# Grouped attention: a third query buffer, max units ahead of the turn, a new order of steps, and the last group's chunk sums on VectorE

## What was changed

The change gives `q_op` three buffers and fills group g + 2 once the scores of group g are done. The turn of the maxima (`T`) moves from the end of a group's steps into its fourteenth string; the eight max units behind it (`AHEAD`) belong to the group after, so eight units are done ahead of group 0. All engines' orders are new lists. The second weight `wffn` shares its place with query buffers, is loaded when group 13's scores are done, scaled on VectorE and split by ScalarE and GpSimd. In the last group, VectorE alone adds chunks 0 to 12, and the totals of chunks 13 to 15 read `probs` itself.

```diff
+QBUFS = 3
...
-LAST_ON_DVE = (1, 3, 4)
-STEPS = ("wwtuusssuusu", "suwuusussuwtu", "suuswuussu", "suwsuussu",
-         "swsususu", "suswsusuu", "ssuswuus", "susuwusuus",
-         "suswsusuu", "ssutusuus", "suswsuusu", "ssuwuuss",
-         "suutwsuussu", "suwussusuu", "stussusuu", "swsssT")
+STEPS = ("uusussuwusu", "ssuuswsu", "suussust", "susuussuwu",
+         "suussuwusu", "susutsusuu", "ssuwwusuus", "suswwwuss",
+         "suuuswwussu", "suutsussuu", "suwsususu", "sutsussuu",
+         "suswususu", "suwwTsussuu", "sustsusuu", "ssusws")
 PV_LAG = 4
 TOTAL_LAG = 2
-LAST_STEPS = ("ssssww", "ssssww", "sssst", "sssstww",
-              "ssssw", "ssssw", "ssssw", "sssstw",
-              "ssssw", "ssssw", "sssswt", "ssssw",
-              "ssssw", "ssssww", "sssswt", "ssssww")
+AHEAD = "".join(STEPS).partition("T")[2].count("u")
+LAST_STEPS = ("ssssww", "sssstw", "sssstw", "ssssw",
+              "ssssw", "ssssw", "ssssw", "ssssw",
+              "ssssw", "ssssw", "ssssww", "ssssw",
+              "ssssw", "ssssw", "ssssw", "ssssw")
+LAST_END = 12
+LAST_TOTALS = KC - LAST_END
...
+REDUCE_STEPS = ("rrrrrrrrrrrrrrrrrrrrrrrrrSrrrrIr"
+                "DrrrrOrrrrrrrrrrrrrrrrrrrrrrNLrr"
+                "rrrrrr")
+EXP_STEPS = ("eeeeeeeeeeeeeeeeeeeeeekeeeeeeeeo"
+                "eeeeeeeeeeeeeeeeeeeeeeeneeeeeeee"
+                "eee")
+SCALE_AT = 5
...
-        wffn = sb("wffn", [P, KE, E])
+        scale_b = sb("scale_b", [P, E])
...
-        q_op = sb("q_op", [AROWS, 2, HG, QB], F32R)
+        q_op = [sb("q_op0", [AROWS, HG, QB], F32R)]
+        with ExitStack() as scope:
+            wffn = scope.enter_context(nc.sbuf_tensor("wffn", [P, KE, E], F32))
+        q_op += [sb(f"q_op{b}", [AROWS, HG, QB], F32R) for b in range(1, QBUFS)]
...
+            if g < NG - 1:
+                wait(eng, added, g * ADDS + adds_through(c))
+            elif c <= LAST_END:
+                wait(eng, last_added, max(c, 1))
...
-            sp.dma_start(wffn[:], w_ffn_t.rearrange("(k p) n -> p k n", p=P)).then_inc(e_loaded, 16)
...
             sp.wait_ge(lo_taken, 2 * UT)
-            fill(0, 0)
-            fill_max(0, 0)
-            sp.wait_ge(hi_taken, 2 * TILES)
-            sp.wait_ge(lo_taken, 2 * TILES)
-            for g in range(1, NG):
-                wait(sp, qk_done, HG * KC * (g - 1))
-                fill(g, g % 2)
-                fill_max(g, g % 2)
+            for g in range(QBUFS - 1):
+                fill(g, g)
+            for g in range(NG):
+                fill_max(g, g % QBUFS)
+                ahead = g + QBUFS - 1
+                wait(sp, qk_done, HG * KC * g)
+                if ahead < NG:
+                    if ahead == QBUFS - 1:
+                        sp.wait_ge(hi_taken, 2 * TILES)
+                        sp.wait_ge(lo_taken, 2 * TILES)
+                    fill(ahead, ahead % QBUFS)
+                elif ahead == NG:
+                    sp.dma_start(wffn[:], w_ffn_t.rearrange("(k p) n -> p k n", p=P)).then_inc(wffn_loaded, 16)
...
-            pool.wait_ge(e_loaded, 48)
-            for k in range(KE):
-                nc.gpsimd.tensor_tensor(wffn[:, k, :], wffn[:, k, :], scale_b[:], ALU.mult).then_inc(scaled, 1)
...
+            for g in range(NG - 1):
+                for i, (start, end) in enumerate(zip(SUM_STARTS, SUM_ENDS)):
+                    at = chunk_sum[:, (g * SUMS + i) % 2, :]
+                    for k in range(start + 1, end + 1):
+                        if k == start + 1:
+                            wait(pool, den_done, g * SUMS + i - 1)
+                        else:
+                            pool.wait_ge(added, g * ADDS + adds_through(k - 1))
+                        pool.wait_ge(exp_done, HG * (g * KC + k + 1))
+                        nc.gpsimd.tensor_tensor(at, probs[:, start % PRING, :] if k == start + 1 else at,
+                                                probs[:, k % PRING, :], ALU.add).then_inc(added, 1)
+            pool.wait_ge(wffn_split, 1)
+            pool.wait_ge(pv_done, NG * KC - TAIL)
+            for c in range(KC - PRING, KC - TAIL):
+                wait_added(pool, NG - 1, c)
+            pool.wait_ge(last_added, LAST_END)
+            nc.gpsimd.tensor_tensor(wffn_lo[:], wffn[:], wffn_hi[:].bitcast(F32), ALU.subtract).then_inc(wffn_split, 1)
...
+            for n in range(0, HG * KC, 2):
+                c, h = divmod(n, HG)
+                if n == 3 * HG:
+                    take(NG - 2)
+                if n == 7 * HG:
+                    round_att(NG - 2)
+                if n == SCALE_AT * HG:
+                    act.wait_ge(scaled, 1)
+                    split_hi(wffn_hi[:], wffn[:], wffn_split)
+                if h == 0:
+                    wait_slot(NG - 1, c)
+                act.wait_ge(qk_done, HG * KC * (NG - 1) + n + 2)
+                nc.scalar.activation(probs[:, c % PRING, h * QB:(h + 2) * QB], wide_room(n // 2),
+                                     ACT.Exp, scale=SCALE).then_inc(exp_done, 2)
...
+            for m in range(AHEAD):
+                reduce_unit(*max_at(m))
+            m = AHEAD
             for g in range(NG - 1):
-                for k in range(UNITS):
-                    if g > 0 and k == SPREAD_AT:
+                for what in REDUCE_STEPS:
+                    if what == "r":
+                        if m < (NG - 1) * UNITS:
+                            reduce_unit(*max_at(m))
+                        m += 1
+                    elif what == "N":
+                        negate(g + 1)
+                    elif what == "L":
+                        negate_lo(g + 1)
...
+            dve.wait_ge(wffn_loaded, 16)
+            dve.wait_ge(e_loaded, 32)
+            nc.vector.tensor_tensor(wffn[:], wffn[:], scale_b[:].unsqueeze(1).to_broadcast([P, KE, E]),
+                                    ALU.mult).then_inc(scaled, 1)
+            at = chunk_sum[:, (NG - 1) * SUMS % 2, :]
+            for k in range(1, LAST_END + 1):
+                if k == 1:
+                    dve.wait_ge(den_done, (NG - 1) * SUMS - 1)
+                else:
+                    dve.wait_ge(last_added, k - 1)
+                if k == 3:
+                    spread(NG - 2)
+                    invert(NG - 2)
+                    divide(NG - 2)
+                if k == 8:
+                    finish_lo(NG - 2)
+                dve.wait_ge(exp_done, HG * ((NG - 1) * KC + k + 1))
+                nc.vector.tensor_tensor(at, probs[:, 0, :] if k == 1 else at, probs[:, k % PRING, :],
+                                        ALU.add).then_inc(last_added, 1)
...
+            def total_of(chunk, first, last):
+                for h in range(HG):
+                    mm = nc.tensor.matmul(den_ps[h * D:(h + 1) * D, :], ones[:], chunk[:, h * QB:(h + 1) * QB],
+                                          start=first, stop=last)
+                mm.then_inc(den_done, 1)
...
+            def last_total(c):
+                if c > LAST_END:
+                    if c == LAST_END + 1:
+                        pe.wait_ge(att_ready, 2 * (NG - 1))
+                    total_of(probs[:, c % PRING, :], c == LAST_END + 1, False)
+                elif c == LAST_END:
+                    wait_added(pe, NG - 1, LAST_END)
+                    total_of(chunk_sum[:, (NG - 1) * SUMS % 2, :], False, True)
...
-            pe.wait_ge(m_filled, 32)
+            for m in range(AHEAD):
+                max_unit(*max_at(m))
+            sums, totals, m = -PV_LAG, -TOTAL_LAG, AHEAD
...
                     elif what == "u":
-                        max_unit(g + 1, unit)
-                        unit += 1
+                        if m < (NG - 1) * UNITS:
+                            max_unit(*max_at(m))
+                        m += 1
                     elif what == "T":
                         turn_max(g + 1)
-            for n in range(sums, NG * KC):
-                weighted_sum(n // KC, n % KC)
-            for n in range(totals, NG * SUMS):
-                total(n // SUMS, n % SUMS)
+            for c in range(LAST_END + 1, KC):
+                if c >= sums - (NG - 1) * KC:
+                    weighted_sum(NG - 1, c)
+                last_total(c)
+            last_total(LAST_END)
```

More of the change, by code:

```diff
@@ L53 @@
 SUM_STARTS = [0] + [end + 1 for end in SUM_ENDS[:-1]]
-LAST_ON_DVE = (1, 3, 4)
-STEPS = ("wwtuusssuusu", "suwuusussuwtu", "suuswuussu", "suwsuussu",
-         "swsususu", "suswsusuu", "ssuswuus", "susuwusuus",
-         "suswsusuu", "ssutusuus", "suswsuusu", "ssuwuuss",
-         "suutwsuussu", "suwussusuu", "stussusuu", "swsssT")
+STEPS = ("uusussuwusu", "ssuuswsu", "suussust", "susuussuwu",
+         "suussuwusu", "susutsusuu", "ssuwwusuus", "suswwwuss",
+         "suuuswwussu", "suutsussuu", "suwsususu", "sutsussuu",
+         "suswususu", "suwwTsussuu", "sustsusuu", "ssusws")
 PV_LAG = 4
 TOTAL_LAG = 2
-LAST_STEPS = ("ssssww", "ssssww", "sssst", "sssstww",
-              "ssssw", "ssssw", "ssssw", "sssstw",
-              "ssssw", "ssssw", "sssswt", "ssssw",
```

(96 more changed lines are left out.)

## The program it belongs to

```python
# x: 1 x 2048 x 512, 16 heads of 32, one key/value head for all
def attn(x, w_attn, w_out):
    q, k, v = split(x @ w_attn.T, [512, 544])
    q, k = rotate(q), rotate(k)
    attn = softmax(einsum('bhqd,bkd->bhqk', q, k) * 32 ** -0.5)
    return einsum('bhqk,bkd->bhqd', attn, v) @ w_out.T
def ffn(x, weight, scale_weight, bias):
    return x @ (weight * scale_weight[:, None]).T + bias
x = x + layernorm(attn(layernorm(x), w_attn, w_out))
x = x + layernorm(ffn(layernorm(x), weight, scale_weight, bias))
```

## The kernel as it stood

| what | value |
|---|---|
| measured time, median of 3 (lowest to highest) | 1155.54 us (1151.96 to 1155.82) |
| profiled execution: its own time, and its span | 1152.9 us, 1150.9 us |
| busy: PE, VectorE, ScalarE, GpSimd | 1073.0 us (93%), 853.6 (74%), 674.3 (59%), 856.1 (74%) |
| one max reduction on VectorE, count | 683 ns, 960 |
| one chunk addition on GpSimd | 4.58 us |
| mean granted clock of TensorE | 0.957 of full speed |

### Its profile

The page is one execution under the profiler, slowest core; times in us unless marked ns, Lnnn a source line. Parts: engine busy times, 40 slices in busy tenths (PEclk is TensorE's granted clock), DMA queues, the critical chain, the costliest instruction groups (busy, mean ns, idle before and its releaser), DMA issues.

```text
span 1150.9 us, 16196 instructions
## 1 busy us (share of the span) xinstructions
PE 1073.0 (93%) x5728; PEld 589.5 (51%) x5728; DVE 853.6 (74%) x1499; ACT 674.3 (59%) x1257; POOL 856.1 (74%) x246
## 2 busy tenths in 40 slices
PE   6999799999999999999999999999999999888995
PEld 5984354545454545454545454545454545336884
DVE  6989676868686868686868686868686868357875
ACT  5540465657565656565656565656565647674564
POOL 2342397979897979797979798979797979852443
PEclk9995798999999999999999999999999989999999
DMA  4230101010101010101010101010101010016531
GB/s 144 69 115 1 28 1 29 1 29 1 29 1 29 1 29 1 29 1 29 1 29 1 29 1 30 1 29 1 29 1 29 1 29 1 1 43 196 165 128 55
DMA packets 36472, 39.16 MB, mean 34 GB/s; under 512 B 5040, under 2 KB 22064, under 8 KB 36400
## 3 DMA queue, kind: packets, MB, share of 16 engines
q1 hardware_dynamic: 36400, 38.23, 11.5%
HBM read 12.78 MB, written 4.19 MB: 15 GB/s over the span
## 4 chain that ended last, share of the span: by engine, by line
PE 80%; issue 5%; DVE 4%; DMA 4%; SPq 3%; POOL 2%; ACT 1%; POOLq 0%; DVEq 0%; ACTq 0%
PE ps L902 23%; PE ps L843 23%; PE o_ps L911 19%; PE ps L804 8%; PE den_ps L922 5%; DVE max_part L627 3%; DMA q_op<-q_lo 3%; SPq L370 2%; SPq L364 2%; PE ps L794 1%; POOL chunk_sum L318 1%; POOL o_t L463 1%; PE o_ps L794 1%; DMA x_in<-x 0%; DVE max_part L632 0%
## 5 line engine op out<-in xcount | busy, mean ns | idle before, releaser
L632 DVE TENSOR_REDUCE max_part<-ps 128x1 f32<-128x512 f32 x960 | 601.7, 683 | 191.1 <-PE ps L843 190.6
L563 ACT ACTIVATE probs<-ps 128x512 f32<-128x512 f32 x960 | 515.2, 596 | 308.6 <-PE ps L902 300.0
L318 POOL TENSOR_TENSOR chunk_sum<-probs 128x2048 f32<-128x2048 f32 x77 | 352.7, 4580 | 137.5 <-ACT probs L563 117.7
L318 POOL TENSOR_TENSOR chunk_sum<-chunk_sum,probs 128x2048 f32<-128x2048 f32 x93 | 426.2, 4582 | 20.1 <-ACT probs L563 13.8
L843 PE MATMUL ps<-k_op,q_op 96*128 96x512 f32 x960 | 365.5, 424 | 39.9 <-DMA q_op<-q_lo 39.8
L902 PE MATMUL ps<-q_op,k_op 98*128 98x512 f32 x1024 | 376.9, 419 | 3.1 <-DMA q_op<-neg_lo 3.1
L843 PEld LDWEIGHTS ps<-k_op,q_op 96*128 96x128 f32 x960 | 182.0, 196 | 203.0 <-DVE max_part L632 86.7
L911 PE MATMUL o_ps<-probs,v_sb 128*32 128x512 f32 x2048 | 274.4, 615 | 0.7 <-ACT probs L567 0.7
L902 PEld LDWEIGHTS ps<-q_op,k_op 98*128 98x128 f32 x1024 | 197.3, 195 | 142.5 <-ACT probs L563 77.4
L911 PEld LDWEIGHTS o_ps<-probs,v_sb 128*32 128x32 f32 x2048 | 44.3, 109 | 103.4 <-ACT probs L563 54.6
L922 PE MATMUL den_ps<-chunk_sum,ones 128*32 128x512 f32 x640 | 84.5, 600 | 3.2 <-POOL chunk_sum L318 2.8
(11 more groups left out here) (76 smaller groups left out, 734.5 us busy)
## 6 DMA issues: line engine op xcount, KB each, us to landing
q_op<-q_hi SPq DMA_DIRECT2D x128, 64.0 KB, 2.0
x_in<-x SPq DMA_DIRECT2D x16, 256.0 KB, 2.6
q_op<-q_lo SPq DMA_DIRECT2D x64, 64.0 KB, 2.0
att_t<-q_hi SPq DMA_DIRECT2D x16, 256.0 KB, 3.2
att_t<-q_lo SPq DMA_DIRECT2D x16, 256.0 KB, 3.4
xe_in<-x SPq DMA_DIRECT2D x16, 256.0 KB, 2.8
out<-o_t SPq DMA_DIRECT2D x16, 256.0 KB, 2.4
wqkv<-w_qkv_t SPq DMA_DIRECT2D x4, 288.0 KB, 4.7
```

The lines of the kernel that those rows point to most:

```text
L318: on.tensor_tensor(at, probs[:, start % PRING, :] if k == start + 1 else at, probs[:, k % PRING, :], ALU.add).then_inc(done, 1)
L563: nc.scalar.activation(probs[:, c % PRING, h * QB:(h + 1) * QB], ps[:, (HG * KC * g + n) % ROOMS, :], ACT.Exp, scale=SCALE).then_inc(exp_d ...
L632: nc.vector.tensor_reduce(max_part[:, k // KB, k % KB:k % KB + 1], unit_room((g - 1) * TURNED + k), AX.X, ALU.max).then_inc(mx_reduced, 1)
```

## Timing with the edit

The kernel now needs 6.1% less time.

The changed kernel takes 1083.85 us (median of 4 runs, 1082.84 to 1085.0); the kernel before, with one more run beside it, 1154.49 us. The ratio is 0.9391, with a 95% interval of 0.937 to 0.9412: 70.6 us faster. The forecast was 1096 us in a range of 1083 to 1116, so the time lies in the range, close to its low end.

What follows compares the result with a forecast made beforehand. The prediction took TensorE to set the time in the 16 groups: 1155.5 us less 34.5 for fill waits, 24 for the clock and 3 for the maxima gave 1094, plus 2 for stalls 1096 us, range 1083 to 1116.

Steps and rivals of the forecast that it cites:

- The waits for the fill would go: At group starts, TensorE's waits for a query buffer's fill go: 39.8 us less the longest, 5.3, leaves 34.5 us.
- The clock would stay up: Without gaps TensorE's clock stays up: 1.7 us lost per group, over 14 groups about 24 us.
- The longest wait, before group 0: The 5.3 us wait before the first group is traded for eight max units, about 5.5 us; counted as nothing.
- The wait of 3.1 us for the maxima ahead of the last group: Ahead of the last group, the earlier turn removes this wait; counted as 3 us.
- Two us were added for stalls on GpSimd and VectorE: In the shorter groups both engines still fit, GpSimd narrowly; single stalls may give some back, 2 us added.
- The last group's twelve additions would hide behind its matmuls: In the last group, twelve sums on VectorE take 2.29 us each once GpSimd is idle, 27 us, hidden behind matmuls.
- the sum: Whole kernel: 1155.5 - 34.5 - 24 - 3 = 1094 us, with 2 us added for stalls: 1096 us.
- The feared slower case: TensorE waits as long for VectorE or GpSimd, clock falls, last-group additions take 61 us: near 1170 us; slower's chance 0.04.

Runs made afterwards that it cites:

- the fill less late: Against the changed kernel with the first head's fill made late: those transfers issued one step earlier, when the last score matmul ahead of the two weighted sums is done; 1102.73 us.

## Review

### Why the prediction was right in its cause and low in its gain

The main cause of the measured gain is that the third query buffer ends the wait of TensorE for the fill of the next group's queries, and with it the fall of TensorE's clock behind that wait. With the third buffer (and the new last group) but the old order of steps, the kernel took 1091.97 us, against 1155.44 before and 1083.85 with the whole change; with TensorE kept busy through the wait by matmuls whose results are thrown away, and the wait itself left in, the kernel before took 1135.24. Point by point:

- The waits for the fill would go, 34.5 us in 14 groups. They did: 39.8 us of such waits before, none after, and a group went from 57.66 to 53.30 us. With the fill of each group's first head made late again in the changed kernel, 29.7 us of waits came back and cost 46.0 us of time.
- The clock would stay up, worth 24 us. The mechanism is right, the term was sized too high: it took one group with a granted clock of 0.97 and multiplied by 14. With nine useless matmuls in each of these waits of the kernel before, and nothing else changed, the clock stayed at 1.00 and the time fell by 20.2 us. Two of the 14 groups had never lost it, and most of the others lost 1.4 us (57.7 against 56.3), not 1.7; two lost 2.8 and 2.9. That the engine's clock has two levels and activity brings the upper one is what the Trainium skill states (TensorE: Matmul & The Clock Gate, section "What's actually happening"); the rows agree, with 0.50 behind a wait and 1.00 in a dense stretch.
- The longest wait, before group 0, would only be traded for the eight units that run ahead. So it was: group 0's first score matmul starts at 127.88 us and started at 128.05. The eight units are then missing from group 14, but that gained nothing: from its turn of the maxima to the last group's first score matmul 7.50 us passed, against 7.40 for the same stretch of the group before it, which has eight units there. TensorE waited there for exponentials instead, 0.8 us at the longest.
- The wait of 3.1 us for the maxima ahead of the last group would go with the early turn. It did; with the old order put back it is there again. But the changed kernel has two waits that the old order has not, 0.8 us for exponentials ahead of the last group and 2.1 us for GpSimd within it, so against the old order little of the 3 us is gained.
- Two us were added for stalls on GpSimd and VectorE. This step missed: in 14 groups TensorE was busy for 746.20 of 746.20 us, though GpSimd was busy for 705.48 of them. The ring of eight chunks was enough at that load.
- The last group's twelve additions would hide behind its matmuls. They did: 2.3 us each but for the first, which met GpSimd and took 5.48. The step missed that the last group itself becomes shorter, 45.6 us against 49.4. It now starts at the full clock (1.00, where the kernel before had 0.70 in 4 us behind the wait for the maxima), but that is not the reason: with the third buffer and the old order of the other groups, the new last group started at a clock of 0.69 in 5.5 us and took 45.0 us. In that run TensorE waited 0.6 us within the group, in the kernel before 3.9 us, of them 2.8 in one wait for GpSimd. Which of the group's new steps and additions brings that was not tried.
- The new order was counted for nothing but the 3.1 us. Against the old order it is worth 6.5 to 8.1 us in all, in the main because most groups take 53.3 us and not 53.8. By a count in the traces, TensorE changes from score and unit matmuls to sums or totals 16 times in a group and not 17, which is some 0.2 us of the 0.5; the rest stays open.

Laid along the span: from group 0's first score matmul to the last group's, 861.8 us became 797.4, 64.3 us less, where the sum had 59.5 (34.5 + 24 + 3 - 2). In that stretch the clock was sized some 4 us too high, and the order and the stalls that did not come made up for more than that. The last group gave 3.9 us and the last stage 1.0 (110.6 us against 111.7), for which the sum held nothing. The feared slower case, near 1170 us, needed the waits to come back in another form; after group 0 has begun, no wait of TensorE in the groups is longer than 2.1 us.

### What to carry to other kernels

A wait of the engine that sets the pace, once in each round, is to be priced with what follows it: here 2.4 us of wait took another 1.4 us or more through the clock in 12 rounds of 14. Before other engines are blamed for a bound, read whether the pacing engine has gaps at all: one transfer issued a round earlier, into a buffer more, was worth far more than the new order of steps (63.5 us with the new last group, against 6.5 to 8.1). A term that is multiplied by the number of rounds should be read from all of them, not from one.

### What the runs showed of the hardware

The clock does not fall behind every wait of one length. In the kernel before, 12 of 14 groups lost it behind waits of some 2.4 us, and two did not. With the fill made late, it fell behind seven of twelve waits of about 2.0 us and behind both of 2.7 and 2.9 us; of two waits of 2.01 and 2.04 us it fell behind the first and not behind the second. With the fill less late, it fell behind none of twelve waits of 0.7 to 0.8 us, not behind one of 1.82, but with one of 2.7. Matmuls whose result is thrown away, in the waits that the kernel before has, made it 1.8% faster (1155.44 to 1135.24 us).

An addition of VectorE that started at 931.16 us while one of GpSimd ran (929.94, for 4.54 us) took 5.48 us instead of 2.29, which ends 2.2 us after GpSimd's end; an addition of GpSimd that started 0.13 us after VectorE's scaling of the second weight took 6.55 us instead of 4.6, longer by 1.95 us, nearly the 2.14 us that the scaling had left. The Trainium skill (SBUF — State Buffer, section "SBUF: two separate sides") states that VectorE with two inputs from SBUF and GpSimd hold a shared port pair in turn, each for a whole instruction; by that rule the second of the two waits for the first, and the trace agrees.
